# A LayerNorm, ternary MLP and attention kernel on one core: the MLP's first product by Strassen's scheme

**Profiler page.** The page is one execution under the profiler, slowest core; times in us unless marked ns, Lnnn a source line. Parts: engine busy times, 40 slices in busy tenths (PEclk is TensorE's granted clock), DMA queues, the critical chain, the costliest instruction groups (busy, mean ns, idle before and its releaser), DMA issues.

```text
span 1099.0 us, 16495 instructions
## 1 busy us (share of the span) xinstructions
PE 1076.9 (98%) x5444; PEld 509.8 (46%) x5444; DVE 657.5 (60%) x1547; ACT 706.4 (64%) x1576; POOL 85.9 (8%) x129
## 2 busy tenths in 40 slices
PE   3999999999999999999999999999999999999998
PEld 1444444545454455454544554454444444444443
DVE  7956676574566654766566646546655455654534
ACT  7766777676676745785766845735749466564764
POOL 0001101000002111000000011100000000000000
PEclk9999999999999999999999999999999999999999
DMA  9566756675555464464534645745647464463744
GB/s 344 120 113 123 177 113 119 122 134 116 91 102 112 99 136 97 76 117 87 106 69 95 113 109 117 161 88 94 141 87 139 90 129 103 92 135 67 135 96 96
DMA packets 389957, 127.99 MB, mean 116 GB/s; under 512 B 378864, under 2 KB 378864, under 8 KB 389360
## 3 DMA queue, kind: packets, MB, share of 16 engines
q1 hardware_dynamic: 383808, 111.20, 51.3%
q0 software_dynamic: 4512, 15.73, 4.8%
q10 hardware_dynamic: 1552, 0.01, 0.1%
HBM read 25.17 MB, written 8.39 MB: 31 GB/s over the span
## 4 chain that ended last, share of the span: by engine, by line
PE 93%; ACT 4%; DVE 1%; issue 1%; DMA 1%; POOL 0%; SPq 0%; ACTq 0%; DVEq 0%
PE H L410 38%; PE A L426 38%; PE S L464 8%; PE S L443 4%; PE SQ L538 2%; ACT scratch L632 1%; ACT qT L717 1%; PE SQ L550 1%; PE SQ L426 1%; ACT scratch L638 1%; PE SQ L546 0%; ACT scratch L646 0%; ACT dump L661 0%; DMA X<-x 0%; ACT xT L735 0%
## 5 line engine op out<-in xcount | busy, mean ns | idle before, releaser
L410 PE MATMUL H<-wf,xT 128*128 128x512 fp8e4 x2048 | 486.4, 380 | 2.9 <-DVE wf L1116 1.8
L426 PE MATMUL A<-wp,scratch 128*128 128x512 fp8e4 x2016 | 475.6, 379 | 0.0
L837 DVE SCALAR_TENSOR_TENSOR scratch<-scratch,kap 128x512 f16<-128x512 f32 x256 | 191.8, 751 | 328.0 <-ACT scratch L654 326.9
L646 ACT ACTIVATE scratch<-H,hscale 128x512 f32<-128x512 f32 x256 | 175.2, 684 | 321.7 <-PE H L410 320.5
L410 PEld LDWEIGHTS H<-wf,xT 128*128 128x128 f16 x2048 | 198.8, 98 | 241.8 <-DVE wf L1116 3.5
L426 PEld LDWEIGHTS A<-wp,scratch 128*128 128x128 f16 x2016 | 197.3, 98 | 237.8
L654 ACT ACTIVATE scratch<-scratch,kap 128x512 f16<-128x512 f32 x256 | 183.4, 717 | 4.5
L661 ACT ACTIVATE dump<-scratch 128x512 f32<-128x512 f32 x256 | 157.5, 615 | 0.0
L830 DVE TENSOR_TENSOR scratch<-scratch 128x512 f16<-128x512 f32 x128 | 87.3, 684 | 2.1 <-ACT scratch L638 1.8
L464 PE MATMUL S<-U,qT 128*128 128x512 f16 x384 | 88.1, 379 | 0.0
L632 ACT ACTIVATE scratch<-X,nbF,rf 128x512 f32<-128x512 f32 x64 | 51.6, 806 | 48.4 <-DVE nbF L824 29.7
(11 more groups left out here) (169 smaller groups left out, 539.7 us busy)
## 6 DMA issues: line engine op xcount, KB each, us to landing
out<-X SPq DMA_DIRECT2D x32, 256.0 KB, 2.4
X<-x POOLq DMA_DIRECT2D x14, 512.0 KB, 4.6
X<-wfT SPq DMA_DIRECT2D x4, 1024.0 KB, 9.3
scratch<-scratch SPq DMA_TRANSPOSE x256, 3.1
scratch<-WT POOLq DMA_DIRECT2D x12, 256.0 KB, 3.1
Gacc<-WT POOLq DMA_DIRECT2D x12, 256.0 KB, 3.1
X<-wpT SPq DMA_DIRECT2D x2, 1024.0 KB, 15.5
scratch<-wpT SPq DMA_DIRECT2D x2, 1024.0 KB, 16.1
```

What stands on the lines that cost most here:

```text
L410: last = nc.tensor.matmul(H[s % 2][:], xT[:, n % 2, DC * h + c, i * P:(i + 1) * P], wf[:, c, j * D:(j + 1) * D], start=(c == 0 and h == 0) ...
L426: last = nc.tensor.matmul(A_of(u)[:], GT[:, Q % T_RING, 4 * h + f, :], wp[:, 4 * j + f, :], start=(j == 0 and f == 0 and h == 0), stop=(j ...
L646: nc.scalar.activation(gf[:, Q % G_RING, :], H[s % 2][:], ACT.Gelu, scale=hscale[:, 0:1], accum_out=g_sum[:, n % 2, i, j:j + 1]).then_inc( ...
L837: V.scalar_tensor_tensor(g[:, D:2 * D], gf[:, Q % G_RING, :], kap[:, 0:1], g[:, 0:D], ALU.mult, ALU.subtract).then_inc(lo_done, 1)
```

**Timings so far.**

| | before |
|---|---|
| median of 3 runs | 1101.5 us (1100.79 to 1102.23) |
| profiled execution, its time | 1100.8 us |
| span in the profile | 1099.0 us |
| granted TensorE clock | 1.0 |
| TensorE matmul busy | 1076.9 us, 98% |
| VectorE busy | 657.5 us, 60% |
| ScalarE busy | 706.4 us, 64% |
| GpSimd busy | 85.9 us, 8% |
| DMA, transposes and stores (q1) | 51.3% of 16 engines' span |

**Task.**

```python
# x: (2, 2048, 512) f32; W: (512, 1536); w_fc: (2048, 512); w_proj: (512, 2048)
def ternarize_weights(w):
    gamma = mean(abs(w))
    return sign(round(w / (gamma + 1e-6))) * gamma          # each weight is -1, 0 or 1 times gamma

def bitlinear(x, w):                                        # LayerNorm, absmax quantisation, ternary product
    xn = layer_norm(x)
    return einsum('bsd,od->bso', xn, ternarize_weights(w))  # value of the straight-through form

def ffn(x): return bitlinear(gelu(bitlinear(x, w_fc)), w_proj)

def attn(x, W, b):
    q, k, v = split(x @ W + b, 3)
    kv = sum(k / norm(k, axis=1) * v, axis=1)
    return q / norm(q, axis=1) * kv

x = x + 0.5 * ffn(layernorm(x))
x = x + attn(layernorm(x), W, b)
x = x + 0.5 * ffn(layernorm(x))
```

**Change tried.** In tiles 1 to 15 the first product is made for 256 rows and 1024 hidden columns at a time, as a 2x2 by 2x2 block product in seven half products (four matmuls each, depth 256) in place of eight. TensorE then issues 28 matmuls for four steps in place of 32. The first product's sums are formed partly by accumulation in PSUM, partly by a PSUM copy on ScalarE and two additions on VectorE for each such group. GpSimd makes the sums of row halves (`sum_rows`) and, once, the sums of the ternary weight blocks (`make_blocks`, `make_T1`). The rows of the MLP (tiles 1 to 15) and the Gram matrix's rows are scaled by VectorE's `tensor_scalar` in place of ScalarE's activation; those of the query product stay on ScalarE. The row scale of the MLP halves (XS 2048 to XF 1024), the ring of turned tiles falls from 6 to 5, and many steps' places in the engines' orders move. Tile 0 keeps the eight products.

```diff
-        xT = sb("xT", [P, 2, 2 * DC, TOK], F16)
+        xT = sb("xT", [P, 2, 28, P], F16)
-        wf = sb("wf", [P, DC, F], F8)
+        wf = sb("wf", [P, 2, 7, 2, D], F8)
+            def product(G, dst, rows, block, start, done):
+                for c in range(2):
+                    for h in range(2):
+                        last = nc.tensor.matmul(dst[:], xT_block(G // 2, rows, h, c), wf[:, G % 2, block, c, :],
+                                                start=start and c == 0 and h == 0, stop=False,
+                                                skip_group_check=True)
+                last.then_inc(done, 1)
+            def fc(n, s):
+                G, t = SUB * (n - 1) + s // 4, s % 4
+                M, N = H[G % 2], H[(G + 1) % 2]
+                if t == 0:
...
+                    pe.wait_ge(gelu_done, STEPS - 1 if G == 0 else STEPS + 4 * (G - 1) + 1)
+                    product(G, M, A11, B11, True, p1_done)
...
+                    product(G, HG, S1, T1, True, p5_done)
+                if t == 1:
+                    pe.wait_ge(p1_copied, G + 1)
+                    product(G, M, S2, T2, False, p6_done)
+                    product(G, N, A12, B21, False, p2_done)
+                if t == 2:
+                    pe.wait_ge(c12_seeded, G + 1)
+                    product(G, M, S3, T3, False, p7_done)
+                    product(G, HG, S4, B22, False, p3_done)
+                if t == 3:
+                    pe.wait_ge(c22_made, G + 1)
+                    product(G, M, A22, T4, False, p4_done)
# ScalarE, once for each group G
+            def copy_p1(G):
+                act.wait_ge(p1_done, G + 1)
+                nc.scalar.activation(H[(G + 1) % 2][:], H[G % 2][:], ACT.Copy).then_inc(p1_copied, 1)
+            def save_p5(G):
+                act.wait_ge(p5_done, G + 1)
+                wait(act, c22_made, G)
+                nc.scalar.activation(E5[:], HG[:], ACT.Copy).then_inc(p5_saved, 1)
# VectorE, once for each group G
+            def seed_c12(G):
+                dve.wait_ge(p6_done, G + 1)
+                dve.wait_ge(p5_saved, G + 1)
+                V.tensor_tensor(HG[:], H[G % 2][:], E5[:], ALU.add).then_inc(c12_seeded, 1)
+            def make_c22(G):
+                Q = STEPS + 4 * G + 2
+                dve.wait_ge(p7_done, G + 1)
+                wait(dve, sq_done, Q - G_RING + 1)
+                V.tensor_tensor(gf[:, Q % G_RING, :], H[G % 2][:], E5[:], ALU.add).then_inc(c22_made, 1)
# VectorE, scaled rows for each 256 rows K; row_A does the same for the Gram rows
+            def row_F(K):
...
+                for i in range(2):
+                    c = 2 * p + i
+                    V.tensor_scalar(vb[:, i, :], X[:, at + i, :], rf[:, c:c + 1], nbF[:, c:c + 1], ALU.mult, ALU.add
+                                    ).then_inc(ln_v["F"], 1)
# GpSimd, for each 256 rows K (halves of 256 columns)
+            def sum_rows(K):
+                tt = nc.gpsimd.tensor_tensor
+                pool.wait_ge(ln_v["F"], SUB + 2 * K + 2)
+                pool.wait_ge(ln_lo["F"], SUB + 3 * K)
+                tt(row_half(S1), row_half(S3), row_half(A22), ALU.add).then_inc(x_summed, 1)
+                pool.wait_ge(x_summed, 4 * K + 1)
+                tt(row_half(S3), row_half(A11), row_half(S3), ALU.subtract).then_inc(x_summed, 1)
+                tt(row_half(S2), row_half(S1), row_half(A11), ALU.subtract).then_inc(x_summed, 1)
+                pool.wait_ge(x_summed, 4 * K + 3)
+                tt(row_half(S4), row_half(A12), row_half(S2), ALU.subtract).then_inc(x_summed, 1)
# the high and low parts, in pieces of 512, 512 and 768 columns for each 256 rows (before: 4 x 512 for each 512 rows)
+        PIECE = ((0, 512, 0), (512, 512, 8), (1024, 768, 16))
+                nc.scalar.activation(hl_part(i, 0), fv[:, at:at + w], ACT.Copy).then_inc(ln_hi["F"], 1)
+                V.tensor_tensor(hl_part(i, 1), fv[:, at:at + w], hl_part(i, 0), ALU.subtract
+                                ).then_inc(ln_lo["F"], 1)
# SyncE, transposes of each piece
-                sp.dma_start(xT[:, k % 2, :, i * P:(i + 1) * P], hl_rows[:, i, :], transpose=True
+                sp.dma_start(xT[:, K % 2, block:block + 2 * w // P, :], hl[:, 2 * at:2 * (at + w)], transpose=True
```

More of the change, by code:

```diff
@@ L39 @@
 XS = 2048.0
+XF = 1024.0
 US = 1024.0
@@ L164, in macaron_kernel @@
         H = [bank("H0"), bank("H1")]
-        A = [bank(f"A{s}") for s in range(3)]
+        HG = bank("HG")
+        A = [bank("A0"), bank("A1")]
         S = [bank("S0"), bank("S1")]
@@ L290, in _ @@
                 for s in range(STEPS):
[L291 to L294, removed]
+                    if n > 0 and s in (0, 3, 4):
+                        turn_x(2 * n - 1, (0, 3, 4).index(s))
+                    if n == 0 and s in (13, 14):
+                        for i in (0,) if s == 13 else (1, 2):
+                            turn_x(0, i)
+                    if 0 < n < 2 * NT - 1 and s == 12:
+                        for i in range(3):
+                            turn_x(2 * n, i)
+                    if n > NT and s in (4, 6):
+                        store(SUB * (n - 1) + (2 if s == 4 else 3))
+                    if n >= NT and s in (12, 14):
+                        store(SUB * n + (0 if s == 12 else 1))
                     turn_g(STEPS * n + s)
@@ L297, in _ @@
                         turn_U(4 * (n - 2) + (s - 4) // 2)
[L298 to L301, removed]
+                    if NT - 1 <= n < 2 * NT - 2 and s in (6, 7, 8, 9):
+                        turn_q(n - (NT - 2), s - 6)
             store(2 * NS - 2)
@@ L421, in proj @@
                 wait_turned_g(pe, Q)
-                if j == 0 and n > 0:
-                    pe.wait_ge(x_sub, u - 2)
+                first, last_q = (j == 0, j == 3) if n == 0 else (s % 8 in (0, 2), s % 8 in (5, 7))
+                if first and n > 0:
+                    pe.wait_ge(x_sub, u - 3 if u < 6 else u - 1)
                 for f in range(4):
@@ L426, in proj @@
                         last = nc.tensor.matmul(A_of(u)[:], GT[:, Q % T_RING, 4 * h + f, :], wp[:, 4 * j + f, :],
-                                                start=(j == 0 and f == 0 and h == 0),
-                                                stop=(j == 3 and f == 3 and h == 1))
+                                                start=(first and f == 0 and h == 0),
+                                                stop=(last_q and f == 3 and h == 1))
                 last.then_inc(proj_done, 1)
@@ L479, in tile @@
                         proj(n - 1, STEPS - LAG + s)
[L480 to L485, removed]
+                    if with_q and s in Q_AT:
+                        q_product(n, Q_AT.index(s))
+                    if with_gram and s in G_AT:
+                        gram(n, G_AT.index(s), with_q)
                     quad(*quad_of(n, s))
@@ L593, in first @@
                     for c in range(FB):
-                        last = nc.tensor.matmul(S[1][:], ones16[:], wp[:, c, :], start=(c == 0),
+                        last = nc.tensor.matmul(HG[:], ones16[:], wp[:, c, :], start=(c == 0),
                                                 stop=(c == FB - 1))
@@ new lines, in tile0, with tile @@
+            def tile0(hooks):
+                for s in range(STEPS):
+                    gelu(0, s)
+                    high(0, s)
+                    square(0, s)
+                    hooks(s)
+                    rows(0, s, False, False, True)
+            def tile(n, with_gram, with_q, nxt, hooks=None):
+                for s in range(STEPS):
+                    G, t = SUB * (n - 1) + s // 4, s % 4
+                    if t == 0:
+                        copy_p1(G)
+                        save_p5(G)
+                        if G > 0:
+                            p, at = (n, s) if s > 0 else (n - 1, STEPS)
+                            square(p, at - 2)
+                            square(p, at - 1)
+                    if t == 1:
+                        gelu(n, s - 1)
+                        high(n, s - 1)
+                        square(n, s - 1)
+                    if t == 2:
+                        for q in (s - 1, s):
+                            gelu(n, q)
+                            high(n, q)
+                    if t == 3:
+                        gelu(n, s)
+                        high(n, s)
+                        square(n, s - 2)
+                    rows(n, s, with_gram, with_q, nxt)
+                    quad(*quad_of(n, s))
@@ L756, in scaled @@
                                              ).then_inc(u_hi, 1)
-            tile(0, False, False, True, first)
+            tile0(first)
             with nc.allow_non_contiguous_dma(reason="the bias, one element per partition"):
@@ L765, in _ @@
             for n in range(4, 2 * NT):
-                tile(n, n <= NT, NT - 1 <= n < 2 * NT - 1, n < 2 * NT - 1, next_q=n < 2 * NT - 2)
+                tile(n, n <= NT, NT - 1 <= n < 2 * NT - 2, n < 2 * NT - 1)
```

(91 more changed lines are left out.)

444 lines of the change are left out of this document (253 added, 191 removed).

**After the run.** About level: a run takes 0.49% more time than it did.

| | before | after |
|---|---|---|
| median of 20 runs each | 1101.6 us | 1106.9 us |
| lowest to highest | 1100.8 to 1102.2 | 1100.7 to 1114.6 |
| ratio after / before | | 1.0049, 95% interval 1.0032 to 1.0065 |
| span in the profile | 1099.0 us | 1105.3 us |
| mean granted TensorE clock | 1.0 | 0.983 |

What follows compares the result with a forecast made beforehand. TensorE, busy 98% of the span, was taken to set the time: 1101.5 - 51.8 = 1049.7 us, plus 12 us of stalls and tile 1's wait, about 1062 us; range 1050 to 1087 us.

Steps and rivals of the forecast that it cites:

- The saving: First product, tiles 1 to 15: 128 matmuls fall to 112 each, 240 in all at 0.216 us, 51.8 us less.
- short stalls: TensorE waits where attention rows, Gram additions or quadratic terms crowd a step; together about 9 us.
- the wait of tile 1 for GpSimd's weight blocks: At tile 1, TensorE waits for GpSimd's last weight blocks; a few us.
- Both fit on average: VectorE and ScalarE keep up by tile, not loosely; each group's copy and two additions have about 2.6 us cover each.
- The way to the other side that was named: In-order VectorE lags in all 60 groups, TensorE waiting 1 us each: 1110 us; slower by over 0.2% given 0.09.
- the 2 to 3 us that were allowed: VectorE's scaled rows, per tile, priced from the threshold comparison that writes 2048 columns in 1.28 us.
- 43 to 53 us a tile: VectorE's busy time in 57.6 us after the change, up from 32 to 42 in 61 us.
- the 1049.7 us of the saving alone: Whole kernel if nothing waits: 1101.5 us less the 51.8 us of matmuls taken away.

**Why the prediction was wrong.**

**The saving was right.** 240 matmuls of 0.216 us, 51.8 us, were said to go, on the ground that TensorE hardly waits after its start. They went (5444 to 5204), at the same pace, and tiles 4 and 11 to 15 are each 2.7 to 3.4 us shorter, near the full 3.5.

**The step that failed is the price of the waits.** The prediction put "short stalls" at 9 us and the wait of tile 1 for GpSimd's weight blocks at a few us, 12 in all. Measured were 58 us, by the tiles' lengths in the profiles. Summing what each pair of following matmuls stood apart beyond the pace gives 66.8 us in the changed kernel and 9.5 in the one before, 57.3 us more, of which some 12 us are matmuls at half clock and some 45 waits. That the loss outweighed the saving is the whole result: 57.3 - 51.8 = 5.5 us, beside 5.3 us by the medians.

**The main cause** is that the change put work into engines that a kernel with TensorE 98% busy had let wait for free, and at a few places that work stood in the way of what TensorE needs next. 47 of the 58 us fall in tiles 0 and 1, at whose border TensorE waited 11.7 us, and in the four tiles with the quadratic terms (5, 6, 9, 10). With GpSimd's new sums left out and one chain of VectorE's short instructions a step later, the matmuls the same, the kernel took 1087.3 us in place of 1106.9, 14 us less than the kernel before. So experiments show the cause of 20 us of the 57, enough to turn the loss into a gain; that of the rest is read from waits.

- *GpSimd's sums take VectorE's time.* The prediction counted GpSimd as an engine of its own, with a wait of a few us at the end. Beside its sums VectorE's two-input instructions stretched from 0.16 to 1.85 us, and two scaled rows from 1.0 to 4.45. With the weight blocks' sums left out the kernel took 1096.1 us, and tile 1 started at 81.1 us in place of 90.4. Moving them did less: made in another order they gave 1100.4 us; made in GpSimd's idle time in tile 0 they gave nothing (1099.8 us with the later chain of the next point, 1097.8 with that chain alone). The row sums cost 6.4 us (1100.5 without them).
- *Shorter cover at crowded steps.* The prediction checked VectorE's load by tile ("Both fit on average") and expected stalls at crowded steps, but priced them low. The scheme takes a PSUM bank for its third sum, so the second product has two banks in place of three, and a residual addition that comes late stops TensorE. The loss of the bank is read from the program and was not tried by itself; what was tried is the work ahead. One chain of 19 short instructions, for the quadratic terms' scales, stood ahead of that addition where TensorE waited 2.3 us for it in tile 6 and 5.3 in tile 10. One step later, with the same work, these two waits went (others of 2.4 and 1.1 us came in tile 10), and the kernel took 1097.8 us.
- *Loads that come late.* Two waits of TensorE, 3.1 us in tile 5 and 3.3 us in tile 10, ended behind VectorE instructions in front of which VectorE had stood 2.0 and 4.2 us for a load. The prediction has no such term. The first load took 5.3 us, as before the change, but was issued 7.6 us later in its tile, from GpSimd's queue behind work that waited for VectorE; the second took 8.0 us from issue to landing against a median of 3.5. In two other kernels' profiles the first took 8.6 and 9.8 us, and TensorE waited 7.4 and 7.7 us behind it. No run tried the loads by themselves.
- *The half clock behind a wait* was not in the sum at all. By the matmuls' distances it cost some 12 us in the profile. With one wait of 11.7 us filled by matmuls of no use, the 48 matmuls behind it took 10.5 us in place of 13.3, but the kernel went only from 1106.9 to 1104.2 us, which is within the noise. The clock goes loosely with the spread of the runs: over the 20 runs the correlation of time and mean granted clock is -0.72, with 1114.6 us at 0.979 and 1100.7 at 0.986, but 1110.1 at 0.985.

**The way to the other side that was named** was an in-order VectorE falling behind in every group, 1110 us. The time came near it, 1106.9, but not by that way: in 60 groups TensorE waited 12 times for one of the two additions of a group, 13.4 us in all, and not once in tiles 4 and 11 to 15. That the number is close is luck.

**Two smaller terms.** VectorE's scaled rows cost 0.54 us each where nothing stretched them. That is 2.2 us a tile for the MLP's rows, and 4.3 us where the Gram matrix's rows are scaled too (tiles 1 to 8), against the 2 to 3 us that were allowed. Their move from ScalarE neither gained nor lost clearly: with it undone the kernel took 1110.3 us in four runs, inside the changed kernel's spread. And VectorE's load was foreseen fairly (43 to 53 us a tile; in windows of about a tile's length, 58 to 62 us, it was 37 to 50 us), which shows that a load by tile says little of the waits.

**What stays open.** With all of GpSimd's sums left out and the chain later the kernel was still some 37 us over the 1049.7 us of the saving alone, 26 of them in tiles 1, 5 and 10. TensorE's waits for the two additions of a group, for the quadratic terms' copies and row products and for turned tiles sum to 24 us in its profile, and the half clock took some 6 us. They lie behind other work in VectorE's queue and behind transfers; no run isolated which. The ring of turned tiles, cut from 6 to 5, was not put back by itself; in the changed kernel TensorE waited for turned tiles 1.3 us in all.

**What to carry to other kernels.**

Where one engine is 98% busy, others' load does not price a change that gives them work between its steps: ask for each new hand-over what stands ahead of it in that queue at the most crowded step, a load included that is issued or lands late, and how many buffers cover it. Work given to an idle GpSimd is not free if VectorE is busy beside it: count it as VectorE's time where VectorE's instructions read two tensors from SBUF or scale f32 rows that lie there. And a wait of TensorE of a few us may cost more than its length, since the matmuls after it can run at half clock.

**What the runs showed of the hardware.**

- GpSimd's `tensor_tensor` holds up VectorE instructions with two SBUF inputs, even over two columns (0.16 to 1.25 and 1.85 us), until its own instruction ends, and the scaled rows in f32 from SBUF (two in 4.45 us in place of 1.0). The hold goes both ways: a GpSimd sum that began inside a two-input VectorE instruction took 3.93 us in place of 2.0 to 2.3. The Trainium skill, VectorE: DVE Perf Modes, Mode 2×_2P, says that an f32 `tensor_scalar` from SBUF to SBUF uses both read ports for its one tensor. The trace agrees that it is the quicker form: 0.54 us beside 0.68 to 0.75 for two-input instructions of 512 columns, and 1.28 beside 2.35 us at 2048.
- The granted clock fell to half (1.2 GHz) in the profile of the changed kernel behind waits of 11.7, 3.2, 2.2, 3.1, 2.3 and 5.3 us, and not behind one of 3.3 us in tile 10, nor behind those of 1.6 us and less. Matmuls of 512 columns then stood 0.427 us apart, in place of 0.216. The length of the wait does not decide alone: in the profile of the kernel whose first long wait was filled with matmuls the clock also fell for 3.4 us at 670 us, where TensorE had waited 0.6 us and then made 64 matmuls of two columns each in 1.75 us; in the changed kernel's it did not fall at that place. The Trainium skill, TensorE: Matmul & The Clock Gate, What's actually happening, gives the same two levels, 1.2 and 2.4 GHz.
- The time of one load from issue to landing is not steady: that of the input rows in tile 5 took 5.3 us in the changed kernel's profile, 8.6 us with the rows scaled on ScalarE and 9.8 us with the blocks made in tile 0.
